# x^T stored piece by piece in DRAM, each load one run of memory

## The edit

The host lays x^T out in DRAM as one flat array, in the order of the six loads. Before, it was an array of (half, partition, chunk, column): a one-chunk load read 128 runs of 2 KB that lay 8 KB apart, a two-chunk load 128 runs of 4 KB that lay 8 KB apart. After, each load reads 256 KB or 512 KB without gaps. The destination in SBUF, the queue, the order and the semaphores of the loads are as before.

```diff
         @block.scalar
         def _(act):
             for n, (h, c0, c1) in enumerate(x_pieces):
-                nc.scalar.dma_start(xT32[:, h, c0:c1, :], xT[h, :, c0:c1, :]).then_inc(x_loaded[n], DMA)
+                start = (h * DC + c0) * P * BANK
+                piece = xT[start:start + (c1 - c0) * P * BANK].rearrange("(p c n) -> p c n", p=P, c=c1 - c0)
+                nc.scalar.dma_start(xT32[:, h, c0:c1, :], piece).then_inc(x_loaded[n], DMA)
...
+    def x_by_pieces(rows):
+        blocks_of_x = rows.reshape(N // BANK, BANK, D // P, P).transpose(0, 3, 2, 1)
+        pieces = [blocks_of_x[0][:, c:c + 1] for c in range(D // P)]
+        pieces += [blocks_of_x[1][:, c:c + 2] for c in range(0, D // P, 2)]
+        return np.ascontiguousarray(np.concatenate([piece.reshape(-1) for piece in pieces]))
...
-        "xT": np.ascontiguousarray(x[core].reshape(N // BANK, BANK, D // P, P).transpose(0, 3, 2, 1)),
+        "xT": x_by_pieces(x[core]),
```

## What the kernel has to compute

```python
# x: (8, 1024, 512), adj: (1024, 1024), four weights of 512 x 512
z_l, z_g, v = h @ W_lang.T, h @ W_grav.T, h @ W_V.T
zn  = z_l / max(norm(z_l), EPS)
A_l = max(zn @ zn.T, 0) * not_eye
A_g = exp(-max(sq + sq.T - 2 * z_g @ z_g.T, 0) / (2 * sigma**2)) * not_eye
K   = w_l * row_stochastic(A_l * adj) + (1 - w_l) * row_stochastic(A_g * adj)
x   = layernorm(x + (K @ v) @ W_O.T)
```

## Where the time went without the edit

| what | value |
|---|---|
| median of 3 timed runs | 203.5 us |
| the profiled execution, its own time | 203.28 us |
| its span, slowest core (core 4) | 201.6 us |
| busy PE / DVE / ACT / POOL | 90% / 77% / 31% / 46% |
| DMA packets, bytes | 5853, 14.85 MB |

### Profiler output for the unedited kernel

How to read it: one execution, slowest core, us unless ns; L and a number is a source line. 1 busy time by engine, 2 the same in 40 slices (tenths; PEclk the granted TensorE clock), 3 DMA queues, 4 the chain that set the end, 5 groups by cost and what they waited for, 6 DMA issues and landing times. The chain is left out here.

```text
span 201.6 us, 2822 instructions; the slowest of 8 cores (198.5 to 201.6 us)
## 1 busy us (share of the span) xinstructions
PE 182.2 (90%) x1062; PEld 99.5 (49%) x1062; DVE 154.6 (77%) x287; ACT 62.0 (31%) x103; POOL 91.8 (46%) x113
## 2 busy tenths in 40 slices
PE   5399969999999999999999999989999995997990
PEld 4144414444444499646554655545565652443480
DVE  0270889799782239997999799899989999999443
ACT  0200571862742213131206134051504141315320
POOL 1000794191000000222696486377774978577821
PEclk9999999999999999999999999999999999999997
DMA  6979939920000000000000000008500001001141
GB/s 83 250 291 235 297 112 397 319 102 0 2 3 0 0 0 3 3 0 0 0 0 5 0 0 0 5 0 202 214 0 3 0 0 52 36 16 54 55 155 53
DMA packets 5853, 14.85 MB, mean 74 GB/s; under 512 B 720, under 2 KB 976, under 8 KB 5712
## 3 DMA queue, kind: packets, MB, share of 16 engines
q1 hardware_dynamic: 4976, 12.59, 19.7%
q10 hardware_dynamic: 864, 2.10, 3.7%
HBM read 12.58 MB, written 2.10 MB: 73 GB/s over the span
## 5 line engine op out<-in xcount | busy, mean ns | idle before, releaser
L438 PE MATMUL banks<-zg 128*128 128x128 f16 (+3 forms) x216 | 25.0, 272 | 0.0
L438 PE MATMUL banks<-zl 128*128 128x128 f16 (+3 forms) x216 | 24.9, 272 | 0.0
L514 PE MATMUL banks<-vo,wg 128*128 128x512 f16 (+1 forms) x120 | 21.9, 336 | 1.3 <-issue 1.3
L400 PE MATMUL banks<-wvo,xs 128*128 128x512 f16 x96 | 22.5, 379 | 0.1
L514 PE MATMUL banks<-vo,wl 128*128 128x512 f16 x96 | 22.0, 379 | 0.0
L400 PE MATMUL banks<-xs,wg 128*128 128x512 f16 x96 | 21.0, 379 | 0.0
L538 PE MATMUL banks<-xT,low_l 128*128 128x512 f32 x32 | 17.2, 696 | 4.0 <-DMA xT<-xT 4.0
L438 PEld LDWEIGHTS banks<-zl 128*128 128x128 f16 x216 | 16.3, 98 | 8.1
L438 PEld LDWEIGHTS banks<-zg 128*128 128x128 f16 x216 | 16.4, 98 | 7.2
L1221 POOL TENSOR_TENSOR norm<-sq,half 128x8 f32<-128x8 f32 x1 | 1.7, 1667 | 38.3 <-DVE sq L929 38.3
L514 PEld LDWEIGHTS banks<-vo,wg 128*128 128x128 f16 x120 | 11.7, 98 | 9.4 <-issue 1.8
(11 more groups left out here) (152 smaller groups left out, 327.0 us busy)
## 6 DMA issues: line engine op xcount, KB each, us to landing
mask<-adj SPq DMA_DIRECT2D x1, 4096.0 KB, 24.6
xs<-x SPq DMA_DIRECT2D x1, 2048.0 KB, 10.4
y<-xs SPq DMA_DIRECT2D x7, 256.0 KB, 2.0
xT<-xT ACTq DMA_DIRECT2D x4, 256.0 KB, 9.6
low_l<-WlT SPq DMA_DIRECT2D x4, 256.0 KB, 9.2
xT<-xT ACTq DMA_DIRECT2D x2, 512.0 KB, 10.2
low_l<-Wg_blocks SPq DMA_DIRECT2D x2, 512.0 KB, 5.1
low_l<-Wv SPq DMA_DIRECT2D x2, 512.0 KB, 7.9
```

Source lines behind the costliest of these rows:

```text
L400: last = nc.tensor.matmul(out, left(a, c), right(b, c), start=(n == 0), stop=(n == len(passes) - 1))
L438: last = nc.tensor.matmul(gram[k][:, place], z[k][:, l, c, tokens], z[k][:, r, c, others], start=(c == 0 and n == 0), stop=(c == DC - 1 an ...
L514: last = nc.tensor.matmul(out, left[:, a, j, :], vo[:, b, j, cols], start=(n == 0), stop=(n == len(passes) - 1))
```

## Expected

The prediction took the first x^T piece's landing, which starts TensorE's projection, to set the end one to one. It took 0.3 us off: 203.5 - 0.3 = 203.2 us, range 202.1 to 204.2.

## On the chip

New time over old: 1.089, so slower.

The change made the kernel slower: 221.3 us against 203.4 us, ratio 1.089 with a 95% interval of 1.086 to 1.092. All four executions after lie between 220.7 and 221.7 us.

A forecast was written before the change was run, and what follows sets the result against it.

The forecast's parts named there:

- The landing of the first piece goes one to one into the end: Start of TensorE's first projection: span less start is 191.7 to 193.2 us on every core, so landing time shifts the end equally.
- The gain is about 0.3 us, at most 1.25 us: First x^T pieces landing earlier: 0.3 us counted, near the 0.4 us gap of median landings; at most 1.25 us, giving 202.3 us.
- The bound of 1.25 us: Most the slowest core could win: first l weights piece read at 7.05 us against 8.30 for the first of x^T.
- Strides do not hold the DMA engines back once they stream: Early loads: 412 GB/s at share 1.07 from 9 to 10 us with mixed pieces, against 197 at 0.73 from 7 to 8.
- The rival named: All eight cores' first reads meet in narrower memory; first piece 2 us later, 205.5 us; no chance of its own given.
- its 3% for slower by over 2%: Whole kernel: chance 0.03 of slower by over 2%, beside 0.94 for within 2% and 0.03 for faster by over 2%.
- The change adds no packets or bytes: x^T loads: no transfer, byte or wait added or removed; packets expected to keep number and size.
- the later pieces have slack: x^T pieces after the first: they have time to spare, as VectorE takes the second-half pieces only at 21.27 us.

## Afterwards

### Why the prediction was wrong

The main cause of the measured outcome is TensorE's granted clock. In one or two pairs of neighbouring cores it falls to 0.81 of full speed at about 11 us and stays there until about 173 us, and those cores take 217.9 to 219.8 us where the others of the same execution take 194.6 to 198.3. It falls because the pieces of x^T now land while TensorE is still at its upper clock level (2.4 GHz) after its warm-up transposes: in the two pairs that fell both cores ran the first projection at 592 ns a matmul from 7 us on, where before every core began it at 1061 to 1193 ns, the lower level (1.2 GHz), after 2.2 us and more of idling. The old layout with 30 warm-up transposes in place of 12 shows it without any change of layout: 223.4 us, ratio 1.100. The new layout without warm-up took 200.8 us, ratio 0.987, and the new layout with TensorE held back until the second pieces had landed took 203.3 us, ratio 1.001.

Point by point:

- **The landing of the first piece goes one to one into the end.** This is the step that failed. Moving the start of the projection was costed only by the shift, and the clock was put at nothing, without a reason. The full clock of the kernel before was kept up by the late landing itself: after 2.2 us and more of idling TensorE began the projection at the lower level, with matmuls of 1061 to 1193 ns. With that gone, four cores ran at 0.81 for 162 us and took some 21 us longer. Where the clock stayed, the step held roughly: on those cores of after span less start is 190.2 to 192.8 us (core 7: 194.6 - 4.4; core 6: 198.2 - 5.4), against 191.7 to 193.2 before. Core 7 gained more than its shift, as its first twenty matmuls took 8.83 us where they had taken 11.48.
- **The gain is about 0.3 us, at most 1.25 us.** This term of the sum was too small by a factor of eight: with no warm-up in either kernel the layout is worth 2.5 us. The bound of 1.25 us compared the first x^T piece with the first piece of the l weights, as the example of what straight memory costs. But those weights share the 16 DMA engines with the x^T loads and were held back along with them: their median landing on core 4 went from 9.2 to 7.2 us untouched. A neighbour on the same resource is no undisturbed reference.
- **Strides do not hold the DMA engines back once they stream.** The prediction read this from 7 to 8 and 9 to 10 us, and these windows lie after the stretch in which the first pieces come. From 2 to 4 us the cores moved 165 to 202 GB/s before and 222 to 341 after.
- **The rival named, that one run of memory would crowd eight cores' reads and delay them by 2 us,** went the wrong way: the pieces landed earlier. Slower came by a way the prediction did not list, and its 3% for slower by over 2% shows that nothing in it had priced the clock.
- **The change adds no packets or bytes, and the later pieces have slack.** Both held: 5853 packets and 14.85 MB in both, and in the first projection TensorE's only recorded wait for x^T is the one at its start (1.51 us on core 4 of after). With only the four first-half pieces laid straight the projection started just as early, at 4.3 to 6.2 us.

Why the landing is earlier is narrower than "one run of memory": with the gaps left in but the rows 10 KB apart in place of 8 KB, and no warm-up, the kernel took 201.0 us against 203.3 us at 8 KB. So most of the gain is the pitch. The Trainium skill, "DMA: Bandwidth & Descriptors", section "Latency and other measured facts", reports a loss of this kind at much larger row pitches that are powers of two (207 GB/s at 512 KiB, 164 at 2 MiB, 103 at 4 MiB), and full rate again with 4 KiB of padding on a pitch of 4 MiB. The runs here agree in kind: 8 KB cost landing time and 2 KB more took most of that away. The page offers the aliasing of memory channels as an inference, and no run here shows the mechanism either.

On the fall itself, the Trainium skill, "TensorE: Matmul & The Clock Gate", section "Seeing it yourself", tells of a peak-current limiter that takes a die to 13/16 of the clock when three of its cores run dense matmuls, and holds it while the load lasts. The depth agrees (13/16 is 0.8125, the windows show 0.81). The extent does not: here it is pairs of cores, with the other pair of the same four at 0.99 to 1.00, and it is released at about 173 us while TensorE is still busy for 10.00 of 10 us. In the kernel before, TensorE is busy for 90% of the span on the slowest core, at a mean granted clock of 0.984 to 1.000 on all eight cores, so dense work alone does not bring it.

What stays open: why both cores of a pair at the upper level matter so early and not later (the falls came at 10.8 to 14.5 us; in the kernel before all cores are at the upper level from about 14 us on, and keep 1.00 until their last microseconds); what inside the chip brings the 0.81; and why one pair of the long warm-up kept its clock in two of five executions. That it takes both cores of a pair is a pattern of the profiled executions, and no run tested it by itself. The fall is a matter of odds: 18 of 20 pairs with the old layout and the long warm-up, 6 of 16 with the change, 5 of 20 with the first-half pieces alone, 1 of 16 with the new layout and no warm-up, 2 of 16 with the pitch of 10 KB and no warm-up (these two at means of 0.91 and 0.82 and not at 0.86), 1 of 40 with the old layout and no warm-up, 0 of 40 with the late start; of the kernel before, 2 of 30 executions. The time of the slowest core takes the worst of four pairs.

### What to carry to other kernels

Before an earlier start on TensorE is counted as a gain, look in the trace at what its idling did: a start at the lower clock level after a wait may be what keeps the granted clock for the rest of the kernel, and then the better load belongs with no warm-up or a shorter one (here without any: 200.8 us in place of 221.3 or 203.4). Read the clock of every core first when a result is 20 us off; four cores that had become faster stood in the same table as four at 0.86. When a load waits early in a kernel, try another row pitch (here 10 KB for 8 KB) before a new layout, and do not judge a transfer by a neighbour that shares its engines.

### What the runs showed of the hardware that was not expected

- The clock of 0.81 is granted to pairs of cores 0-1, 2-3, 4-5 and 6-7. On the four cores of the profiled execution it begins between 10.5 and 11.5 us and ends between 172 and 174 us, so one event early on costs about 162 us at 0.81: here 21 us of span, since only part of the time hangs on TensorE. With the old layout and 30 warm-up transposes it begins at 12.3 to 14.5 us and ends between 175 and 176 us, again after 161 to 164 us.
- The level of the first matmuls differs from core to core, and the idling before them does not settle it alone. After 2.2 us and more (all cores of before) the longest took 1061 to 1193 ns; after 1.5 and 2.1 us (cores 4 and 2 of after) none took over 702 ns, but after 1.0 and 1.7 us (cores 6 and 1 of after) some took 1192 ns too, and so did some on core 5, which had not waited at all. On core 6 of before the granted clock itself read 0.50 to 0.51 from 8 to 11 us, and that core had the shortest span of the eight all the same (198.5 us).
- A pitch of 8 KB on one queue's reads slowed the straight reads of the other queue: without warm-up, 7.6 to 9.9 us to landing over the eight cores against 5.7 to 7.3 us at 10 KB.
